# Mixing that starts from the tokens, and a gate bias added by VectorE

### Which function is being tuned?

```python
x = layernorm(h)
gate_logits = jax.nn.softmax(x @ gate_w + gate_b, axis=-1)
selected = (gate_logits >= 0.1)
weights = gate_logits * selected
weights = weights / where(sum(weights) == 0, 1, sum(weights))
out = 0
for e in range(8):
    out = out + weights[:, e:e + 1] * (x @ expert_w[e] + expert_b[e])
h = h + out
```

### Which lines change?

The gate's bias is loaded broadcast to all 128 partitions. The matmul of a row of ones with the bias is gone, as is the row of ones; VectorE adds the bias to the logits into a new tile `g_sum`, from which the maximum and the exponential read. In the mixing the chain of the even experts starts from `hidden`, the bias is added to the chain of the odd ones, and one addition of the two chains writes `hidden`: two additions behind the last product where there were three.

```diff
-        gateb_sb = sb("gateb_sb", [1, EXPERTS])
+        gateb_sb = sb("gateb_sb", [T, EXPERTS])
+        g_sum = sb("g_sum", [T, 2, EXPERTS])
...
-            (gateb_sb[:], gate_b),
+            (gateb_sb[:], gate_b.to_broadcast([T, EXPERTS])),
...
                 def gate(u):
                     pe.wait_ge(n2T_ready, n[u])
-                    mm(pback[u][:, 0:EXPERTS], ones_row[:], gateb_sb[:], start=True, stop=False)
                     for k in range(KD):
                         last = mm(pback[u][:, 0:EXPERTS], n2T[:, u, k, :], gatew_sb[:, k, :],
-                                  start=False, stop=(k == KD - 1))
+                                  start=(k == 0), stop=(k == KD - 1))
                     last.then_inc(gate_done, 1)
...
                 def gate(u):
                     act.wait_ge(gate_max, n[u])
-                    nc.scalar.activation(g_exp[:, u, :], pback[u][:, 0:EXPERTS], ACT.Exp,
+                    nc.scalar.activation(g_exp[:, u, :], g_sum[:, u, :], ACT.Exp,
                                          bias=g_small[:, u, 0:1], accum_out=g_small[:, u, 1:2]).then_inc(gate_exp, 1)
...
                 def gate(u):
                     dve.wait_ge(gate_done, n[u])
-                    V.tensor_reduce(g_small[:, u, 0:1], pback[u][:, 0:EXPERTS], AX.X, ALU.max,
+                    V.tensor_tensor(g_sum[:, u, :], pback[u][:, 0:EXPERTS], gateb_sb[:], ALU.add).then_inc(gate_sum, 1)
+                    dve.wait_ge(gate_sum, n[u])
+                    V.tensor_reduce(g_small[:, u, 0:1], g_sum[:, u, :], AX.X, ALU.max,
                                     negate=True).then_inc(gate_max, 1)
...
-                            if g == 0:
+
+                            if e == 1:
                                 last = V.tensor_scalar(a[:, u, :], p, g_w[:, u, e:e + 1], None, ALU.mult)
                             else:
                                 last = V.scalar_tensor_tensor(out=a[:, u, :], in0=p, scalar=g_w[:, u, e:e + 1],
-                                                              in1=a[:, u, :], op0=ALU.mult, op1=ALU.add)
+                                                              in1=a[:, u, :] if e else seq(hidden, i, u),
+                                                              op0=ALU.mult, op1=ALU.add)
                         last.then_inc(moe_read[g], 1)
                     dve.wait_ge(moe_read[QUARTERS - 1], n[u])
-                    V.tensor_tensor(acc[:, u, :], acc[:, u, :], acc2[:, u, :], ALU.add).then_inc(mix_step[0], 1)
                     dve.wait_ge(bias_done, n[u])
-                    dve.wait_ge(mix_step[0], n[u])
-                    V.tensor_tensor(acc[:, u, :], pback[u][:, 0:D], acc[:, u, :], ALU.add).then_inc(mix_step[1], 1)
-                    dve.wait_ge(mix_step[1], n[u])
-                    V.tensor_tensor(seq(hidden, i, u), seq(hidden, i, u), acc[:, u, :], ALU.add).then_inc(h3_done, 1)
+                    V.tensor_tensor(acc2[:, u, :], pback[u][:, 0:D], acc2[:, u, :], ALU.add).then_inc(mix_step, 1)
+                    dve.wait_ge(mix_step, n[u])
+                    V.tensor_tensor(seq(hidden, i, u), acc[:, u, :], acc2[:, u, :], ALU.add).then_inc(h3_done, 1)
                     ln_stat(2, u, n[u], seq(hidden, i, u), h3_done)
```

More of the change, by code:

```diff
@@ L102, in tower @@
         ln_eps_col = sb("ln_eps_col", [128, 1])
-        ones_row = sb("ones_row", [1, 128])
         wexp_sb = sb("wexp_sb", [128, KD, D])
@@ L250, in tower @@
         xn2T_done, n2T_ready = sem("xn2T_done"), sem("n2T_ready")
-        gate_done, gate_max, gate_exp = sem("gate_done"), sem("gate_max"), sem("gate_exp")
+        gate_done, gate_sum = sem("gate_done"), sem("gate_sum")
+        gate_max, gate_exp = sem("gate_max"), sem("gate_exp")
         gate_step = sems("gate_step", 5)
@@ L255, in tower @@
         moe_done, moe_read = sems("moe_done", 4), sems("moe_read", 4)
-        mix_step = sems("mix_step", 2)
+        mix_step = sem("mix_step")
         h3_done = sem("h3_done")
@@ L455, in convolved @@
                 if isinstance(i, int):
-                    pool.wait_ge(dve_set, 7)
+                    pool.wait_ge(dve_set, 6)
                 k, y = KD - 1, mixed[:, KD - 1, u0:u1, :]
@@ L920, in _ @@
             pe.wait_ge(prep_copied, 4)
-            pe.wait_ge(dve_set, 4)
+            pe.wait_ge(dve_set, 3)
             over_pairs(pe, body)
@@ L1019, in _ @@
             by_chunk(keff_sb[:], pfront[1][:, 0:D])
-            act.wait_ge(dve_set, 6)
+            act.wait_ge(dve_set, 5)
             def body(i, front, back, rec):
@@ L1308, in _ @@
             V.memset(stT[:], 1.0).then_inc(dve_set, 1)
-            V.memset(ones_row[:], 1.0).then_inc(dve_set, 1)
             dve.wait_ge(pool_set, CONSTANTS + 1)
@@ L1313, in _ @@
                             ALU.add).then_inc(dve_set, 1)
-            dve.wait_ge(dve_set, 5)
+            dve.wait_ge(dve_set, 4)
             dve.wait_ge(pool_set, CONSTANTS)
```

### What does the profiler show before the change?

The page is one execution under the profiler, slowest core; times in us unless marked ns, Lnnn a source line. Parts: engine busy times, 40 slices in busy tenths (PEclk is TensorE's granted clock), DMA queues, the critical chain, the costliest instruction groups (busy, mean ns, idle before and its releaser), DMA issues.

```text
span 591.5 us, 9139 instructions
## 1 busy us (share of the span) xinstructions
PE 526.8 (89%) x2919; PEld 317.7 (54%) x2934; DVE 447.4 (76%) x1122; ACT 247.7 (42%) x765; POOL 203.6 (34%) x421
## 2 busy tenths in 40 slices
PE   2789989989999999999998997984569999999994
PEld 1566557456556556555555644632236555565663
DVE  1254788898798789789789787485679998988863
ACT  1174255146246236226317417413345555454431
POOL 6402243233323123113113203120346766775311
PEclk9999999999999999999999998995579999999997
DMA  6800000000000000000000000004200000000000
GB/s 183 277 11 11 9 1 21 9 0 9 18 0 9 9 0 0 0 1 0 0 0 0 0 0 2 1 1 84 58 2 9 20 9 18 10 19 11 18 19 18
DMA packets 13518, 12.76 MB, mean 22 GB/s; under 512 B 2795, under 2 KB 12724, under 8 KB 13492
## 3 DMA queue, kind: packets, MB, share of 16 engines
q1 hardware_dynamic: 12212, 10.34, 6.6%
q0 software_dynamic: 1280, 2.11, 1.3%
HBM read 8.25 MB, written 2.10 MB: 17 GB/s over the span
## 4 chain that ended last, share of the span: by engine, by line
PE 54%; DVE 12%; issue 10%; POOL 9%; ACT 8%; SPq 4%; DMA 2%; DVEq 0%; POOLq 0%; ACTq 0%
PE psum L673 19%; PE psum L627 5%; SPq L392 4%; PE psum L640 3%; DVE neg_max L1350 3%; POOL u_now L528 3%; POOL hq L509 3%; PE psum L755 3%; PE psum L775 3%; PE psum L591 3%; PE psum L739 3%; ACT probs L1036 2%; PE psum L948 2%; PE psum L978 2%; PE psum L964 2%
## 5 line engine op out<-in xcount | busy, mean ns | idle before, releaser
L673 PE MATMUL psum<-expw_sb,n2T 128*128 128x512 f32 x256 | 116.5, 597 | 0.0
L446 POOL TENSOR_TENSOR rstd<-meanvar,ln_eps_col 128x1 f32<-128x1 f32 x64 | 12.7, 199 | 257.4 <-DVE meanvar L1331 257.2
L948 PE MATMUL psum<-wguT,n2T 128*128 128x512 f32 (+1 forms) x192 | 81.7, 576 | 0.0
L1036 ACT ACTIVATE probs<-psum,neg_max 128x128 f32<-128x128 f32 x256 | 69.1, 418 | 27.7 <-DVE neg_max L1350 27.7
L673 PEld LDWEIGHTS psum<-expw_sb,n2T 128*128 128x128 f32 x256 | 46.2, 190 | 45.9 <-issue 45.9
L1004 ACT ACTIVATE probsT<-psum 128x512 f32<-128x512 f32 (+2 forms) x88 | 39.6, 463 | 49.4 <-PE psum L627 30.7
L948 PEld LDWEIGHTS psum<-wguT,n2T 128*128 128x128 f32 x192 | 37.7, 198 | 38.8 <-issue 33.6
L978 PE MATMUL psum<-wdT,probsT 128*128 128x256 f32 x192 | 49.8, 402 | 0.1
L1416 DVE SCALAR_TENSOR_TENSOR acc<-psum,g_w,acc 128x256 f32<-128x256 f32 x96 | 42.1, 479 | 7.5 <-PE psum L673 3.1
L1183 ACT ACTIVATE probs<-u_now 64x16 f32<-64x16 f32 x128 | 27.4, 214 | 47.4 <-POOL u_now L528 31.8
L1350 DVE TENSOR_REDUCE neg_max<-psum 128x4 f32<-128x512 f32 x64 | 40.3, 679 | 6.0 <-PE psum L617 3.8
(11 more groups left out here) (172 smaller groups left out, 980.2 us busy)
## 6 DMA issues: line engine op xcount, KB each, us to landing
expw_sb<-in_expert_w SPq DMA_DIRECT2D x8, 256.0 KB
expw_sb<-hidden SPq DMA_DIRECT2D x16, 128.0 KB
result<-res SPq DMA_DIRECT2D x16, 128.0 KB
w_raw<-in_w_down SPq DMA_DIRECT2D x1, 704.0 KB, 9.1
w_raw<-in_w_gate SPq DMA_DIRECT2D x1, 640.0 KB, 7.2
w_raw<-in_w_up SPq DMA_DIRECT2D x1, 640.0 KB, 7.6
wexp_sb<-in_w_expand SPq DMA_DIRECT2D x1, 256.0 KB, 3.2
wproj_sb<-in_w_project SPq DMA_DIRECT2D x1, 256.0 KB, 3.3
```

The source lines that it names most:

```text
L673: last = mm(pq[:, g, :], n2T[:, u, k, :], expw_sb[:, k, EPQ * g:EPQ * (g + 1), :].rearrange("p e n -> p (e n)"), start=(k == 0), stop=(k = ...
L948: last = mm(pgu[u][:, c0:c1], xqT[:, u, k, :], wguT[:, k, c0:c1], start=(k == 0), stop=(k == KD - 1))
L1036: last = nc.scalar.activation(probs[:, u, h, :], pq[:, g, j * T:(j + 1) * T], ACT.Exp, bias=neg_max[:, u, h:h + 1])
```

### What were the times without the change?

| what | value |
|---|---|
| median of 3 executions (lowest, highest) | 592.85 us (592.38, 594.3) |
| the profiled execution, its span | 593.54 us, 591.5 us |
| TensorE matmul busy | 526.8 us (89%) |
| VectorE busy | 447.4 us (76%) |
| ScalarE, GpSimd busy | 247.7 us, 203.6 us |
| granted TensorE clock, mean | 0.958 |
| chain that ended last, by engine | PE 54%, DVE 12%, issue 10%, POOL 9%, ACT 8% |
| L1414, first product of each chain (no third operand) | x32, 13.9 us, mean 475 ns |
| L1416, later products (with a third operand) | x96, 42.1 us, mean 479 ns |
| L1420, sum of the two chains | x16, 7.0 us, mean 438 ns |

### What was predicted before the run?

The prediction took the token-pair loop's 46.03 us chain, through TensorE, VectorE and ScalarE, as the bound. Gains of 0.5 + 0.5 us a pair over 8 pairs gave 585 us, 585.3 with small new waits; range 583.0 to 589.5.

### What happened to the run time?

The kernel now needs 1.1% less time.

The changed kernel took 585.69 us (median of 4, 584.27 to 586.57) against 592.62 us (median of 4, 591.31 to 594.3): ratio 0.9885, 95% interval 0.9864 to 0.9906. The profiled execution's span fell from 591.5 to 583.6 us.

What follows compares the result with a forecast made beforehand.

Steps and rivals of the forecast that it cites:

- the last quarter waits for whichever engine is later: Last quarter of experts, second half: TensorE 0.69 us sooner, VectorE 0.4 after waiting 0.17, so start about 0.5 us sooner.
- TensorE comes 0.69 us sooner: At the second half's last quarter: both bias matmul passes, 0.38 and 0.31 us of each pair's chain, leave TensorE.
- VectorE gains 0.1 us at the first gate: First half: the added bias step falls into VectorE's 0.33 us wait for the gate matmul, which ends 0.38 us sooner.
- loses 0.2 at the second: Second gate: VectorE has no idle time there, so the added bias step costs it some 0.2 us.
- gains 0.5 by the first mixing: First half's mixing: one add of 0.43 us goes, 0.5 with its wait, and VectorE arrives 0.5 us sooner.
- the tail's 0.5 us count whole: Behind the second half's last quarter: the removed add gives 0.5 us whole, as the next maxima can take it.
- The side on which the time would have been 595 us: Delayed weights bring VectorE 0.3 us later to both mixings, shortened tail waits for scores: 2.4 us more; slower, chance 0.03.
- this stretch VectorE's alone: End of each pair, before the next pair's maxima: the chain of waits was said to run on VectorE alone.
- 8 pairs of 1.0 us: Whole token-pair loop: 0.5 us at the last quarter plus 0.5 behind it per pair, 8 us in all, giving 585 us.
- one or two small waits: Over the whole kernel: small new waits may keep one or two of the gains, so 585.3 us instead of 585.

### Why was the prediction right?

**The main cause.** The changed kernel takes 585.69 us instead of 592.62, because each pass of the pair loop is 1.12 us shorter: 44.91 us from one write of the hidden state to the next instead of 46.03. Two pieces make it. Behind the second sequence's last products one addition of three is gone, and from the start of those products to the next pair's score maxima VectorE needs 4.14 us instead of 4.67: 0.53 us. Ahead of it, the last quarter of experts starts 0.59 us sooner after the preceding maxima (40.75 instead of 41.34 us), because TensorE and VectorE both come to it sooner. The same two pieces of the middle pair (step 4), in each kernel that was run:

| kernel | maxima to last quarter, us | last quarter to next maxima, us |
|---|---|---|
| before | 41.34 | 4.67 |
| gate's part alone | 41.22 | 4.66 |
| mixing's part alone | 41.34 | 4.14 |
| gate's part and the first sequence's mixing | 40.75 | 4.60 |
| the whole change | 40.75 | 4.14 |

With the mixing alone changed the step was 45.48 us, with the gate alone 45.90 us: 0.55 and 0.13 us, together 0.68 of the 1.12. The missing 0.44 us exist only if both are done, and the table shows where: at the arrival at the last quarter.

**Forecast: the last quarter waits for whichever engine is later, so both parts are needed to move it. Right.** With the gate's part alone VectorE, which had run without a stop, set the start, 0.12 us sooner. With the mixing alone VectorE waited 0.37 us there for TensorE, and the start did not move. With the gate's part and the first sequence's mixing, but the old tail, the step was 45.37 us, 0.53 us below the gate's part alone: the first sequence's removed addition, far from the end of the pass, was turned into time as soon as TensorE came earlier too.

**Forecast: TensorE comes 0.69 us sooner, the sum of the two bias matmuls' pieces of the chain. The sum was 0.1 us too high, and its halves were wrong.** In the first half 0.38 us of matmul gave 0.09: from the start of the first gate's matmuls to the transpose of the second sequence's tokens TensorE took 6.97 us instead of 7.06. VectorE finished those tokens only 0.09 us sooner, and TensorE's wait for them rose from 0.30 to 0.53 us. The tokens come from VectorE behind its gate steps, and the added step of 0.18 us lies there. With the bias left out on both engines that wait was 0.30 us again, and the loop's step 44.67 us. In the second half 0.31 us of matmul gave 0.50: from the start of the key projection to the first expert matmul TensorE took 1.41 us (244.04 to 245.45) instead of 1.91 (249.94 to 251.85).

**Forecast: VectorE gains 0.1 us at the first gate, loses 0.2 at the second, gains 0.5 by the first mixing, so is 0.4 us sooner. Right in its sum.** It had 0.17 us of idle time before the last quarter and now has none, while the quarter starts 0.59 us sooner: 0.42 of that are its own. With the gate's part alone, where only the gain and the loss at the gates act, the 0.17 us of idle time were gone and the quarter started 0.12 us sooner: VectorE came 0.05 us later, against the 0.1 forecast.

**Forecast: the tail's 0.5 us count whole, as the next scores are early enough. Right, 0.53 us.** The side on which the time would have been 595 us, with the shorter tail spent waiting for scores, did not come: the maxima start 0.80 us behind the first of the matmuls that add the mask to the scores, and VectorE does not wait for TensorE before them. The forecast called this stretch VectorE's alone; in fact VectorE waits in it for GpSimd's step of the layer norm, 0.32 us, and did so before (0.33 us), so the shortening passed through it whole. The reserve was 1.32 us before, so a further cut of the tail may meet the scores; no run tries it.

**Forecast: 8 pairs of 1.0 us, less one or two small waits: 585.3 us. The total was right, its make-up less so, and that the two times agree to 0.4 us is in part luck.** The six steady steps gave 6.8 us, where 6.0 was forecast; the new wait of 0.23 us in the first half is already inside them. The last pair gave 1.2 us back. Its attention part met a longer stretch of low granted clock, which goes with it in all six traces (below). And 1.5 us of the 2.4 gained up to the end of the first pair lie ahead of the loop, where eight embedding matmuls that the change does not touch took 2.01 us instead of 3.50. They took 2.01 us in the four other traces too, with the old gate or with the old mixing, which speaks for a matter of that one execution of the kernel before and not of the change; a second trace of it, which could settle it, is missing. The profile has a granted clock of 1.00 under both, so the reason is open. The two nearly cancel in this pair of traces. In the times, 6.9 us are left.

### What carries over to other kernels?

Where two engines meet at one point and one has only 0.1 to 0.2 us of slack, shortening the later one alone is worth at most that slack, and shortening the earlier one nothing (here 0.12 us by the gate, 0.00 by the first mixing, 0.59 by both). Price both arrivals before a part of a change is judged, and judge it together with its partner. A step moved from a busy engine to one that looks idle is not free if the idle time belongs to a dependence chain: follow what the chain's end releases on the first engine. When a gain is a per cent or less, read it from the length of the steady loop's pass, and use the whole time only beside the granted clock.

### What did the runs show of the hardware?

**The last pair's clock goes with 2 to 3 us of the whole time.** In the last pair the attention begins with idle time on TensorE. Stretches of 6 us of that pair (us, then the busy time of each engine, then the granted clock, DMA share, GB/s), first the kernel before, then the changed one, then the one with the gate's part alone:

```profile
353.10:359.10 6.00, 3.41 (x41) 1.59 (x34) 5.43 (x11) 2.79 (x12) 2.04 (x5) 0.89 0.00 0
359.10:365.10 6.00, 5.80 (x49) 4.11 (x48) 3.59 (x7) 4.79 (x17) 3.66 (x5) 0.83 0.02 4
```

```profile
343.90:349.90 6.00, 3.94 (x46) 2.15 (x46) 5.44 (x11) 2.79 (x12) 2.04 (x5) 0.99 0.00 0
349.90:355.90 6.00, 6.00 (x41) 4.64 (x39) 2.93 (x5) 4.91 (x18) 3.66 (x5) 0.50 0.01 4
355.90:361.90 6.00, 5.67 (x27) 4.01 (x26) 2.82 (x5) 3.70 (x12) 0.00 (x0) 0.66 0.00 0
```

```profile
349.40:355.40 6.00, 3.21 (x36) 1.61 (x31) 5.43 (x11) 2.79 (x12) 2.03 (x5) 1.00 0.00 0
355.40:361.40 6.00, 4.71 (x50) 3.67 (x50) 4.22 (x7) 5.93 (x21) 3.67 (x5) 1.00 0.01 4
```

After a stretch in which TensorE was busy for 3.2 to 4.0 of 6 us, the granted clock fell to the 1.2 GHz level (0.50) for a whole stretch in the changed kernel, for part of two in the kernel before, and not at all with the gate's part alone. The last pair took 45.60, 44.39 and 43.58 us. The other three fit: 46.37 us at 0.50 and 0.67 with the gate's part and the first mixing, 43.65 us at 0.89 and 0.83 with the mixing alone, and 42.04 us at 1.00 throughout without the gate's bias. Set against step 4 of the same trace, the last pair was 0.7 and 1.0 us longer where the low level held for a whole stretch, 1.6 and 1.8 us shorter where it held for part of two, and 2.3 and 2.6 us shorter where the clock did not fall. What decides between them was not found: the stretch before was busy for 3.2 to 4.0 us in all six, and the least busy of them (3.21 us) had no fall behind it. The Trainium skill, page "TensorE: Matmul & The Clock Gate", section "What's actually happening", gives 1.2 and 2.4 GHz as the two states one will see, and says of the number of matmuls that run at the lower one at a kernel's start that it is "run-variable". These traces show that a fall inside a kernel also comes and goes between nearly equal kernels. That it does so between executions of one kernel is not shown, as each has one trace; the mean clocks of 0.958 and 0.953 with the mixing's part alone point to it.

**A matmul over one row cost here as much as one over 128.** The bias matmul contracts over a single row and writes 8 columns; each of its passes took 258 ns, those of the gate itself, over 128 rows, 261 ns. The weight loads ahead of them, all of 128 columns, took 184 ns each with one row and 190 ns with 128 (medians of the kernel before). The Trainium skill, same page, section "LDWEIGHTS (loading the stationary operand)", states that the columns of the weights set a load's time and not the contracted rows; by that rule, the trace agrees. In the second half its removal gave 0.50 us where its own piece of the chain shows 0.31: the gate's four passes behind it fell from 0.54 to 0.34 us too, and a gap of 0.33 us before its weight load is gone. Where that gap comes from was not tried.

**A third operand costs next to nothing here.** VectorE's product with an add took 477 ns reading the tokens and 479 ns reading its accumulator; the product alone, without a third operand, took 474 ns.
